# Attention with absorbed weights and a sparse feed-forward: the softmax shift in one operation from a table, squares of the absorbed weights on ScalarE, the raw value sum copied by VectorE

### What does this kernel compute?

```python
q_c = hidden_size @ Wq_c.T + bq_c                      # 192 latents
q = (q_c @ Wq_up.T + bq_up).reshape(b, s, NH, Q_HEAD).transpose(0, 2, 1, 3)
kv = hidden_size @ Wkv_c.T + bkv_c
kv_nope, kv_rope = (kv[..., :KV_LORA], kv[..., KV_LORA:])
kvu = (kv_nope @ Wkv_up.T + bkv_up).reshape(b, s, NH, QK_NOPE + V_HEAD).transpose(0, 2, 1, 3)
k_nope, v = (kvu[..., :QK_NOPE], kvu[..., QK_NOPE:])
k_rope = jnp.broadcast_to(kv_rope[:, None, :, :], (b, NH, s, QK_ROPE))
k = jnp.concatenate([k_nope, k_rope], axis=-1)
scores = jnp.einsum('bhqd,bhkd->bhqk', q, k) / np.sqrt(Q_HEAD)
attn = jax.nn.softmax(scores, axis=-1)
o = jnp.einsum('bhqk,bhkv->bhqv', attn, v)
out = jnp.einsum('bhsv,Hv->bsH', o, Wo) + bo
```

### Which lines change?

1. In the attention loop VectorE made the shift with two instructions, top = mx * unscale + c and shift = (c + LIFT) - top. Now one instruction makes shift = c_lift - mx * unscale, and c_lift holds (c + LIFT) - c, which is LIFT up to rounding, where it held c + LIFT.
2. The raw value sum O of a head is copied to osum by VectorE at the start of a turn, where ScalarE did it. GpSimd's products with osum and TensorE's next use of O wait for that copy.
3. In the preparation the bound on the queries is a root of sums of squares where it was built of largest absolute values: VectorE's two reduce_max of a weight group go, ScalarE squares the high parts behind the split and sums them, and a square root on ScalarE with a few small steps follows the last group.

```diff
-        wmax, wtop, reach = sb("w_max", [P, NH // HG, 2]), sb("w_top", [P, 2]), sb("q_reach", [P, 2])
+        wsum, rooted, root, reach = (sb(n, s) for n, s in (("w_squares", [P, 2, 1 + NH // HG]), ("root_of", [P, 4]), ("roots", [P, 4]), ("q_reach", [P, 2])))
+        junk = [sb(f"squares{i}", [P, HG, P]) for i in range(2)]
...
+            nc.gpsimd.memset(wsum[:], 0.0).then_inc(wsum_clear, 1)
+            nc.gpsimd.memset(f32(split[1][:, :, 0, :]), 0.0).then_inc(wsum_clear, 1)
+            nc.gpsimd.memset(f32(split[1][0:QB, :, 2, :]), 0.0).then_inc(wsum_clear, 1)
...
+            pe.wait_ge(q_step, 1)
             mm(psA[0:NH, 0:1], bqk[:], ones[:], start=True, stop=True).then_inc(bsum_done, 1)
...
-                nc.scalar.activation(wabs[:, :, P:3 * P], wl[:, :, P:3 * P], ACT.Abs).then_inc(wabs_ready, 1)
+                nc.scalar.activation(wabs[:, :, P:3 * P], wl[:, :, P:3 * P], ACT.Square).then_inc(wabs_ready, 1)
+                act.wait_ge(wsum_clear, 3)
+
+            def squares(g, i):
+
+                act.wait_ge(split_done, g + 2)
+                act.wait_ge(squared, 2 * g + 3)
+                nc.scalar.activation(junk[0][:], f32(split[i][:, :, 0, :]), ACT.Square,
+                                     accum_out=wsum[:, 0, ds(g + 1, 1)]).then_inc(squared, 1)
+                nc.scalar.activation(junk[1][0:QB], f32(split[i][0:QB, :, 2, :]), ACT.Square,
+                                     accum_out=wsum[0:QB, 1, ds(g + 1, 1)]).then_inc(squared, 1)
...
                     read_projected(n, range(3))
                     read_turned(nxt, (0, 1))
                     read_absorbed(n, 0)
+                    squares(2 * n - 1, 1)
                     read_turned(nxt, (2, 3))
                     read_absorbed(n, 1)
+                    squares(2 * n, 0)
                 else:
                     read_projected(n, (0,))
                     read_absorbed(n, 0)
+                    squares(2 * n - 1, 1)
                     read_projected(n, (1,))
                     read_absorbed(n, 1)
+                    squares(2 * n, 0)
                     read_projected(n, (2,))
+                    squares(2 * n + 1, 1)
...
             turns(act, head, turn)
             act.wait_ge(bsum_done, 1)
             nc.scalar.activation(bsum[0:NH, :], psA[0:NH, 0:1], ACT.Copy).then_inc(bsum_out, 1)
             act.wait_ge(bsum_out, 1)
+            act.wait_ge(q_step, 2)
+            nc.scalar.activation(root[:], rooted[:], ACT.Sqrt).then_inc(roots_out, 1)
...
                 dve.wait_ge(split_out[i], 16 * n + 1)
+                dve.wait_ge(squared, 2 * g + 1)
                 high, low = split[i][:, :, 0, :], split[i][:, :, 1, :]
-                v.reduce_max(wmax[:, ds(g, 1), 0], full[:, :, 0, :], AX.XY, apply_absolute_value=True)
-                v.reduce_max(wmax[0:QB, ds(g, 1), 1], full[0:QB, :, 1, :], AX.XY, apply_absolute_value=True)
                 v.tensor_copy(high, full[:, :, 0, :]).then_inc(half_done, 1)
                 v.tensor_copy(split[i][0:QB, :, 2, :], full[0:QB, :, 1, :]).then_inc(half_done, 1)
...
             def reach_of_queries():
 
-                dve.wait_ge(qbound_done, 1)
-                v.scalar_tensor_tensor(out=bound[:, 1:3], in0=psT[0][:, 0:2], scalar=NORM_MAX, in1=pbabs[:, 1:3],
-                                       op0=ALU.mult, op1=ALU.add).then_inc(q_step, 1)
-                dve.wait_ge(split_done, groups + 1)
-                v.reduce_max(wtop[:], wmax[:].rearrange("p g s -> p s g"), AX.X).then_inc(q_step, 1)
-                dve.wait_ge(q_step, 2)
-                v.tensor_tensor(reach[:, 1:2], wtop[:, 1:2], bound[:, 2:3], ALU.mult).then_inc(scale_out, 1)
+
+                dve.wait_ge(squared, 2 * groups + 3)
+                v.reduce_max(rooted[:, 2:4], wsum[:], AX.X).then_inc(q_step, 1)
+                dve.wait_ge(roots_out, 1)
+                v.scalar_tensor_tensor(out=bound[:, 1:3], in0=root[:, 0:2], scalar=NORM_MAX, in1=pbabs[:, 1:3],
+                                       op0=ALU.mult, op1=ALU.add).then_inc(scale_out, 1)
                 dve.wait_ge(scale_out, 3)
-                v.scalar_tensor_tensor(out=reach[:, 0:1], in0=wtop[:, 0:1], scalar=bound[:, 1:2], in1=reach[:, 1:2],
+                v.tensor_tensor(reach[:, 1:2], root[:, 3:4], bound[:, 2:3], ALU.mult).then_inc(scale_out, 1)
+                dve.wait_ge(scale_out, 4)
+                v.scalar_tensor_tensor(out=reach[:, 0:1], in0=root[:, 2:3], scalar=bound[:, 1:2], in1=reach[:, 1:2],
                                        op0=ALU.mult, op1=ALU.add).then_inc(q_step, 1)
 
...
-                    reach_of_queries()
+                    dve.wait_ge(qbound_done, 1)
+                    v.tensor_copy(rooted[:, 0:2], psT[0][:, 0:2]).then_inc(q_step, 1)
...
             turns(dve, head, turn)
+            reach_of_queries()
             scale_of_queries()
             dve.wait_ge(c_done, 1)
             v.tensor_copy(keep["c_all"][:].rearrange("p (n h u) -> p n u h", n=NB, h=NH),
-                          psA[:].rearrange("p (n u h) -> p n u h", n=NB, h=NH))
-            v.tensor_scalar(keep["c_lift"][:].rearrange("p (n h u) -> p n u h", n=NB, h=NH),
-                            psA[:].rearrange("p (n u h) -> p n u h", n=NB, h=NH), LIFT, None, ALU.add)
+                          psA[:].rearrange("p (n u h) -> p n u h", n=NB, h=NH)).then_inc(c_ready, 1)
+
+            dve.wait_ge(c_ready, 1)
+            v.scalar_tensor_tensor(out=keep["c_lift"][:], in0=keep["c_all"][:], scalar=LIFT, in1=keep["c_all"][:],
+                                   op0=ALU.add, op1=ALU.subtract)
...
                 for u in range(UN):
-                    if u == 0 and two:
-                        if not isinstance(g, int) or g >= 3:
-                            act.wait_ge(onorm_ready, g - 2)
-                        act.wait_ge(pv_done, g - 1)
-                        nc.scalar.activation(osum[:], O[:], ACT.Copy).then_inc(o_out, 1)
                     if u == 1 and on and exists(g + 1):
                         high_q(g + 1, h + 1 if not isinstance(g, int) else (h + 1) % NH, 1 - par)
...
                 def negated(u):
                     col = par * UN + u
                     at = ds((b * NH + h) * UN + u, 1)
-                    bias, lifted = keep["c_all"][:, at], keep["c_lift"][:, at]
                     dve.wait_ge(max_ready, 4 * g + u + 1)
-
-                    v.scalar_tensor_tensor(out=top[:, col:col + 1], in0=mx[:, col:col + 1], scalar=keep["unscale"][:, 0:1],
-                                           in1=bias, op0=ALU.mult, op1=ALU.add).then_inc(top_ready, 1)
-                    dve.wait_ge(top_ready, 4 * g + u + 1)
-                    v.tensor_tensor(shift[:, col:col + 1], lifted, top[:, col:col + 1], ALU.subtract).then_inc(shift_ready, 1)
+                    v.scalar_tensor_tensor(out=shift[:, col:col + 1], in0=mx[:, col:col + 1], scalar=keep["unscale"][:, 0:1],
+                                           in1=keep["c_lift"][:, at], op0=ALU.mult, op1=ALU.subtract,
+                                           reverse1=True).then_inc(shift_ready, 1)
 
                 for u in range(UN):
+                    if u == 0 and two:
+                        if not isinstance(g, int) or g >= 3:
+                            dve.wait_ge(onorm_ready, g - 2)
+                        dve.wait_ge(pv_done, g - 1)
+                        v.tensor_copy(osum[:], O[:]).then_inc(o_out, 1)
                     if u == 1 and one:
```

More of the change, by code:

```diff
@@ L124, in prepare @@
             sem(n) for n in ("wabs_ready", "bound_done", "bound_out", "power_out", "scale_out", "k_scaled"))
-        qbound_done, q_step, reach_done, term_turned, top_spread = (
-            sem(n) for n in ("qbound_done", "q_step", "reach_done", "term_turned", "top_spread"))
+        qbound_done, q_step, reach_done, term_turned, top_spread, squared, wsum_clear, roots_out, c_ready = (
+            sem(n) for n in ("qbound_done", "q_step", "reach_done", "term_turned", "top_spread", "squared", "wsum_clear",
+                             "roots_out", "c_ready"))
         wc_high, wc_ready, bsum_done, bsum_out, cT_done, cT_out, c_done = (
@@ L157, in _ @@
             nc.gpsimd.memset(ones_all[:], 1.0).then_inc(const, 1)
-            nc.gpsimd.memset(wmax[:], 0.0).then_inc(const, 1)
-            pool.wait_ge(const, 6)
+            pool.sem_inc(squared, 1)
+            pool.wait_ge(const, 5)
             nc.gpsimd.affine_select(out=ident[:], in_=ident[:], compare_op=ALU.not_equal, fill=1.0, base=0,
@@ L270, in head @@
             def head(n):
-                pe.wait_ge(const, 7)
+                pe.wait_ge(const, 6)
                 turned(n, range(UN))
@@ L364, in head @@
             def head(n):
-                act.wait_ge(const, 6)
+                act.wait_ge(const, 5)
                 deviation(n)
@@ L592, in attention @@
         recip_row = [sb(f"recip_row{i}", [P, BLK]) for i in range(2)]
```

(6 more changed lines are left out.)

### What did one profiled run look like?

The page is one execution under the profiler, slowest core; times in us unless marked ns, Lnnn a source line. Parts: engine busy times, 40 slices in busy tenths (PEclk is TensorE's granted clock), DMA queues, the critical chain, the costliest instruction groups (busy, mean ns, idle before and its releaser), DMA issues. The chain is left out here.

```text
span 2116.9 us, 38219 instructions
## 1 busy us (share of the span) xinstructions
PE 1948.3 (92%) x11020; PEld 1208.0 (57%) x11020; DVE 1838.8 (87%) x3000; ACT 1511.3 (71%) x2616; POOL 1237.3 (58%) x1345
## 2 busy tenths in 40 slices
PE   7889999999988899999999999999888898989799
PEld 5645555555555555555555555655555555555477
DVE  6669999999899999999899999898899999998674
ACT  4367777777777777777777777777677777777544
POOL 3236666666665656666656666666665555656620
PEclk9899999999999999999999999999999999999899
DMA  5421111111111111111111111111111111111201
GB/s 184 157 76 30 39 40 40 40 30 40 41 32 39 30 40 40 30 40 40 41 30 40 40 34 36 40 40 40 31 30 40 30 33 37 31 39 26 77 20 60
DMA packets 74311, 95.21 MB, mean 45 GB/s; under 512 B 25857, under 2 KB 48417, under 8 KB 74273
## 3 DMA queue, kind: packets, MB, share of 16 engines
q1 hardware_dynamic: 70176, 86.33, 15.9%
q0 software_dynamic: 4096, 8.40, 1.3%
HBM read 83.95 MB, written 10.75 MB: 45 GB/s over the span
## 5 line engine op out<-in xcount | busy, mean ns | idle before, releaser
L866 ACT ACTIVATE PTH<-X 128x512 f16<-128x512 f32 x1024 | 555.8, 596 | 233.1 <-PE X L775 233.1
L918 DVE TENSOR_TENSOR PTL<-X,PTH 128x512 f16<-128x512 f32 x1024 | 657.7, 683 | 54.2 <-ACT PTH L866 52.1
L883 ACT ACTIVATE prob<-S,shift,unscale 128x1024 f32<-128x1024 f32 x512 | 620.2, 1211 | 97.3 <-DVE shift L938 96.2
L775 PE MATMUL X<-ident,prob 128*128 128x128 f32 x4096 | 548.9, 277 | 122.6 <-ACT prob L883 122.6
L927 DVE TENSOR_REDUCE mx<-S 128x1 f32<-128x1024 f32 x512 | 621.6, 1214 | 11.2 <-PE S L795 11.2
L775 PEld LDWEIGHTS X<-ident,prob 128*128 128x128 f32 x4096 | 456.4, 141 | 286.5 <-ACT prob L883 146.9
L793 PE MATMUL S<-kvTH,qeH 128*128 128x512 f16 x1024 | 391.8, 383 | 2.8 <-POOL qeL L702 2.8
L794 PE MATMUL S<-kvTL,qeH 128*128 128x512 f16 x1024 | 392.2, 383 | 0.0
L795 PE MATMUL S<-kvTH,qeL 128*128 128x512 f16 x1024 | 392.2, 383 | 0.0
L737 POOL TENSOR_TENSOR onormH<-osum,recip_row 128x512 fp32r<-128x512 f32 x128 | 196.2, 1533 | 277.6 <-ACT osum L892 277.6
L938 DVE TENSOR_TENSOR shift<-c_lift,top 128x1 f32<-128x1 f32 x512 | 252.7, 494 | 57.2
(11 more groups left out here) (232 smaller groups left out, 2194.7 us busy)
## 6 DMA issues: line engine op xcount, KB each, us to landing
recip_row<-row_scratch SPq DMA_DIRECT2D x128, 256.0 KB, 4.2
weff<-weff_scratch SPq DMA_DIRECT2D x128, 192.0 KB, 4.1
wv<-in_wv POOLq DMA_DIRECT2D x128, 64.0 KB, 4.0
raw<-in_raw SPq DMA_DIRECT2D x8, 772.0 KB, 5.0
weff_scratch<-w_split SPq DMA_DIRECT2D x8, 768.0 KB, 5.1
x<-in_x SPq DMA_DIRECT2D x4, 1024.0 KB, 6.8
x_all<-in_x SPq DMA_DIRECT2D x3, 1024.0 KB, 6.8
out<-y SPq DMA_DIRECT2D x3, 1024.0 KB, 4.2
```

The lines of the kernel that those rows point to most:

```text
L775: last = nc.tensor.transpose(X[:, k % 2, j * P:(j + 1) * P], prob[unit][:, tile * P:(tile + 1) * P], ident[:])
L866: nc.scalar.activation(PTH[p][:, part:part + 4, unit * P:(unit + 1) * P], X[:, k % 2, :].rearrange("p (k c) -> p k c", k=4), ACT.Copy).the ...
L883: nc.scalar.activation(prob[u][:], S[:, u % 2, :], ACT.Exp, bias=shift[:, col:col + 1], scale=keep["unscale"][:, 0:1], accum_out=rs[:, col ...
L918: v.tensor_tensor(PTL[p][at], X[:, k % 2, :].rearrange("p (k c) -> p k c", k=4), PTH[p][at], ALU.subtract).then_inc(low_out, 1)
```

### How fast was the old version?

| | before |
|---|---|
| median of 3 runs | 2106.07 us (2104.74 to 2110.47) |
| profiled execution: its time, its span | 2118.55 us, 2116.9 us |
| granted clock of TensorE, mean | 0.984 |
| PE busy | 1948.3 us, 92% |
| DVE busy | 1838.8 us, 87% |
| ACT busy | 1511.3 us, 71% |
| POOL busy | 1237.3 us, 58% |
| mean DMA rate | 45 GB/s |

### What happened to the run time?

Faster: a run takes 3.3% less time than it did.

| | before | after |
|---|---|---|
| median of 4 runs each | 2106.75 us (2104.74 to 2110.47) | 2036.53 us (2035.19 to 2039.91) |
| ratio | | 0.9667, 95% interval 0.9648 to 0.9686 |
| span of the profiled execution | 2116.9 us | 2036.2 us |
| first query copy qef (end of the preparation) | 109.1 us | 97.6 us |
| first to last qef (the attention loop) | 1844.5 us | 1777.1 us |

The kernel is 70.2 us faster by the medians, and its trace is 80.7 us shorter: 11.5 us before the loop, 67.4 us in it, 1.8 us behind it.

A forecast was written before the change was run, and what follows sets the result against it. Bound in the attention loop, mostly by a ring of ScalarE's exp, TensorE's transposes and the PTH copies, with late shifts adding 96.2 us. Sum: 2106 - 96 + 12 + 3 = 2025 us, range 2000 to 2062.

The forecast's parts named there:

- late exps in some turns: Attention loop: GpSimd's 1.5 us products delay VectorE's top and shift, so the exp waits; lateness totals 96.2 us over 512 exps.
- the later copy of osum on VectorE: Start of a turn: copying behind the previous head's last shift keeps GpSimd's products off it; helps return nearly all 96 us.
- this way to lose: Attention loop: later copy and moved stalls delay the first two shifts, 1 us each over 128 turns; about 2140 us; slower 0.05.
- taking osum off ScalarE: Attention loop: removing the 0.6 us copy gains nothing itself, since ScalarE already waits 0.72 us for the projection after that slot.
- lose two short instructions with each shift: VectorE in the loop: gains 0.7 us of copy per turn, loses two short instructions per slot, and stays within the turn.
- The 96.2 us that the exps waited for shifts: Attention loop: total lateness of the shift over 512 exps; nearly all expected back, entered as 96 us saved.
- The 12 us put down for GpSimd's later products: Attention loop: GpSimd runs about 0.8 us later, so its last products may stall the second shift; 12 us added.
- 3 us longer: Preparation: VectorE drops two 0.7 us maxima per group, ScalarE gets two squares and a square-root tail; about 3 us more.
- The sum, 81 us off: Whole kernel: the forecast total, 2106 - 96 + 12 + 3 = 2025 us.

### Why was the prediction right on the total and wrong on its parts?

Main cause. The shift of the softmax was made by two dependent instructions on VectorE of 0.22 and 0.16 us, and in the turns that were too long GpSimd's products of 1.5 us held one of them or both until a product was over. With the shift in one instruction, its table filled to match and nothing else changed, the kernel took 2042.7 us, 66.7 us less than the kernel before beside it, and the attention loop went from 1844.5 to 1771.7 us. That is more than the full change took from the loop (1844.5 to 1777.1 us). The one instruction averaged 261 ns there, for 219 at its shortest, so it mostly got in ahead of the product and was not held at all.

- The prediction laid the loss to late exps in some turns, in which GpSimd's products with osum, the raw value sum, hold the last shift of a head and its exp. That was right: normal turns take 13.93 us, and in stretches turns of 14.86 and 16.36 us alternate. With one wait added to the old kernel, so that GpSimd starts behind that shift, the stretches went and the time fell by 47.1 us to 2062.3 us. The Trainium skill states such a lock in SBUF — State Buffer, section "SBUF: two separate sides": VectorE and GpSimd share a pair of ports, an operation takes it for its whole length, and a VectorE operation with two SBUF inputs needs it against a GpSimd operation that reads SBUF. The traces agree: a shift of 0.22 us lasted 1.58 us beside GpSimd's products, and a reciprocal with one SBUF input, put in ahead of the shift, took 162 to 165 ns in all of 512 cases.
- The step that failed is the credit given to the later copy of osum on VectorE. The prediction held it for a safeguard of the last shift, beside the shorter chain. Alone it made the kernel 3.0% slower (2178.1 us): it moved GpSimd's products onto the first shift of the next head, whose two halves were held 0.82 and 1.46 us, and TensorE waited 0.30 us for osum. With the copy put back on ScalarE the changed kernel took 2033.9 us and its loop was 6.1 us shorter. The prediction had named this way to lose, the stalls moved to the next shifts. It occurs with two instructions; with the copy alone the exps waited for the shift in 121 cases of 512, in the changed kernel in 28.
- That taking osum off ScalarE gives nothing by itself was right: with the copy back there the changed kernel was no slower.
- VectorE was said to lose two short instructions with each shift. The change puts one in the place of two, so it loses one; the sum does not rest on it.
- The 96.2 us that the exps waited for shifts were counted in full. With the shift in one instruction alone the waits fell to 5.0 us, but the loop by only 72.8 us. A late exp had hidden other waits, which came back: in a turn of 16.36 us of the kernel before the exps waited 0.83 and 2.21 us for the shift, 3.04 us together, while the turn was 2.43 us longer than a normal one, and ScalarE found the next projection ready where it otherwise waits 0.72 us.
- The 12 us put down for GpSimd's later products holding up the next shifts had the right sign and were too much: the loop with the copy on VectorE is 6.1 us longer than with it on ScalarE.
- The preparation was forecast 3 us longer and became shorter: the first qef starts at 97.6 us instead of 109.1. In three traces with the new preparation it starts at 97.6, 98.1 and 100.2 us, in five with the old one from 106.0 to 109.4 us. The prediction priced ScalarE's squares and the tail, but gave no value to VectorE's two maxima of 0.7 us in each weight group, though other engines waited behind them: ScalarE's standard deviation of a block of tokens waited 8.00 and 7.93 us for VectorE's statistics before and 5.34 and 5.29 us after. From one block's standard deviation to the next (45.77 and 64.23 us before, 41.80 and 59.20 after) a block fell from 18.46 to 17.40 us. TensorE's granted clock does not explain most of it. From 60 to 100 us it is 0.93, 0.92 and 0.89 in the traces with the new stage, and 0.83, 0.84, 0.87, 0.91 and 0.95 with the old one, and with 0.91 and 0.95 the old stage still ended at 106.0 us, 5.8 us or more behind the new one.
- The sum, 81 us off, met the traces (80.7 us), because three errors cancel: 96 us for 73, 12 us for 6, and 3 us lost for about 11 gained. That is luck. The medians fell by 70.2 us only. The stall was read from an execution of 2118.55 us, 11.8 us longer than the median of the kernel before, and subtracted from the median. As the number of long turns varies (with the new preparation and the old loop four runs took 2066 to 2090 us, and the trace of one had 35 long turns for 47), the likely reason is that this execution had more of them than the median one. It had 12 in two stretches inside the last block, which took 20.1 us more than twelve normal turns; no trace of a shorter execution of the same kernel shows it.

What stays open: what starts a stretch inside a block and what ends one, and how much of the cure is the one instruction fewer that can be held and how much that the last one is issued sooner. With a reciprocal ahead of the one-instruction shift the last one is issued 0.15 us sooner behind the row maximum than in the kernel before, and that was enough.

### What carries over to other kernels?

Look at the shortest duration of a tiny VectorE instruction beside its mean. Where the mean is a multiple, as 494 ns against 159 for the second half of the shift here, ask what holds it; a chain of such instructions can pay once for each. In this kernel those that read two operands from SBUF were held and one that read a single operand was not, so the first kind is worth fusing first. Moving the other engine's work later moved the collision here, so ask which instruction stands where the work goes. And before a stall of a profiled execution is subtracted from a median, compare that execution with the median: a loop that can fall into a slower rhythm has its stalls unevenly, and a list of the distances from turn to turn shows it.

### What did the runs show of the hardware?

- By the recorded starts a tiny VectorE instruction can begin just before a GpSimd product and still last as long: in the kernel before, the first half of a shift began at 1611.34 us, 0.04 us ahead of a product, and took 1.58 us, while a second half that began 0.03 us ahead (1204.89 against 1204.92 us) took its 0.16 us. Recorded starts this close do not tell which of the two was held.
- Between two GpSimd products back to back VectorE gets in one of two dependent instructions, and the second waits for the next product: in the kernel before, the two halves of the shift at 592.97 and 594.51 us took 1.51 and 1.45 us, for work of 0.22 and 0.16 us.
- The collision sustained itself: once begun, a stretch of long turns in the kernel before lasted 3 to 15 turns, and inside it turns of 14.86 and 16.36 us alternated, a mean of (14.86 + 16.36) / 2 = 15.61 us, though every turn asks for the same work as one of 13.93 us.
